# Values one step later, projection in one run, three halves for the exponentials, and moved bias loads and scales

## The diff under test

On TensorE the values and denominators of tile t-1 stand between blocks A and B of step t, and the projection of tile t-2 runs in one piece after the transposes. So that the probabilities can live a step longer there are three half buffers for them, in rotation; the third is the part of the bias buffer that holds the second half of `b_val`, which is loaded when the attention has nearly ended. The other bias loads are issued at steps 21 and 24, and the transpose of the first quantised tile is issued ahead of the last step's weight transposes. VectorE's order in a step becomes residual, layernorm statistics, first maxima, denominators, second maxima, scaled output, `place_m`; the totals and scales of the weights move into step 16, and ScalarE has an order of its own for that step.

```diff
--- before.py
+++ after.py
@@ -140,6 +140,12 @@
...
         pairs = (S, ST, TD)
+        late_bias = b_up[:, 1, 2 * D:].rearrange("p (g n) -> p g n", n=D)
+        PT_halves = (PT[:, 0:2, :], late_bias, PT[:, 2:4, :])
+        def probs(t, pair):
+            return PT_halves[(t.n * 2 + pair) % 3]
         Y2 = (Y, O)
@@ -215,10 +221,10 @@
...
                 load_k(t.ahead(4))
-                load_v(t.ahead(2))
                 used(t)
...
                     load_w(t.ahead(2), chunk)
+                load_v(t.ahead(2))
@@ -249,10 +255,11 @@
...
             straight(14, 16, between)
-            straight(16, 26, second_pass)
-            straight(26, 32, second_pass)
+            straight(16, 21, second_pass)
             sp.dma_start(b_up[:, 0, :], b_gate.unsqueeze(0).to_broadcast([P, HIDDEN])).then_inc(b_up_in, 16)
-            sp.dma_start(b_up[:, 1, :], b_val.unsqueeze(0).to_broadcast([P, HIDDEN])).then_inc(b_up_in, 16)
+            straight(21, 24, second_pass)
+            sp.dma_start(b_up[:, 1, 0:2 * D], b_val[0:2 * D].unsqueeze(0).to_broadcast([P, 2 * D])).then_inc(b_up_in, 16)
+            straight(24, 31, second_pass)
@@ -280,6 +287,9 @@
...
             straight(0, 1, turn_x)
+            sp.wait_ge(den_done, TILES - 1)
+            sp.dma_start(b_up[:, 1, 2 * D:], b_val[2 * D:].unsqueeze(0).to_broadcast([P, 2 * D])).then_inc(b_up_in, 16)
+            straight(31, 32, second_pass)
             straight(-1, 0, step2)
@@ -365,8 +375,8 @@
...
             def step(t):
+                ln(t.ahead(3))
                 low_o(t.ahead(-1))
-                ln(t.ahead(3))
@@ -408,8 +418,8 @@
...
                     act.wait_ge(shifted, t.n * 2 + pair + 1)
-                    wait(act, den_done, t.n)
-                    act.activation(PT[:, 2 * pair:2 * pair + 2, :], ST[:], ACT.Exp, scale=SCALE).then_inc(exp_done, 1)
+                    wait(act, den_done, t.n - 1 + pair)
+                    act.activation(probs(t, pair), ST[:], ACT.Exp, scale=SCALE).then_inc(exp_done, 1)
@@ -444,21 +454,31 @@
...
                 sum_abs(t, 1)
-                high_o(t.ahead(-1))
                 exps(t, 1)
...
                 sum_abs(t, 2)
+                high_o(t.ahead(-1))
+            def between(t):
+                exps(t, 0)
+                exps(t, 1)
+                place_k(t.ahead(2))
+                place_q(t.ahead(2))
+                high_o(t.ahead(-1))
+                for part in range(3):
+                    round_w(t, part)
+                signs(t)
...
                 round_w(t, 1)
-                high_o(t.ahead(-1))
                 exps(t, 1)
...
                 round_w(t, 2)
+                high_o(t.ahead(-1))
                 signs(t)
@@ -522,7 +542,8 @@
...
-            straight(16, 30, second_pass)
+            straight(16, 17, between)
+            straight(17, 30, second_pass)
             act.wait_ge(means_ready, 1)
@@ -597,26 +618,24 @@
...
                     for g in range(GROUPS):
-                        last = pe.matmul(O[rows(g), :], v_in[:, t.half, rows(g)], PT[:, g, :], start=True, stop=True)
+                        last = pe.matmul(O[rows(g), :], v_in[:, t.half, rows(g)], probs(t, g // 2)[:, g % 2, :], start=True, stop=True)
                     last.then_inc(pv_done, 1)
...
                     for g in range(GROUPS):
-                        last = pe.matmul(DEN[rows(g), :], ones[:, 0:HD], PT[:, g, :], start=True, stop=True)
+                        last = pe.matmul(DEN[rows(g), :], ones[:, 0:HD], probs(t, g // 2)[:, g % 2, :], start=True, stop=True)
                     last.then_inc(den_done, 1)
-            def project(t, heads):
-                if t.there():
-                    if heads[0] == 0:
-                        pe.wait_ge(ol_ready, t.n + 1)
-                        wait(pe, x_done, t.n)
-                    for hd in heads:
+            def project(t):
+                if t.there():
+                    pe.wait_ge(ol_ready, t.n + 1)
+                    wait(pe, x_done, t.n)
+                    for hd in range(PER_GROUP):
                         part = slice(hd * P, (hd + 1) * P)
...
                         last = pe.matmul(Y[:], oL[:, t.half, part], wcH[:, hd, :], start=False, stop=(hd == PER_GROUP - 1))
-                    if heads[-1] == PER_GROUP - 1:
-                        last.then_inc(wc_done, 1)
+                    last.then_inc(wc_done, 1)
@@ -629,7 +648,7 @@
...
                 less_maxima(t, 0)
-                project(t.ahead(-2), (0, 1))
+                values(t.ahead(-1))
                 weights(t)
@@ -637,9 +656,8 @@
...
                 turn_q(t.ahead(2))
-                project(t.ahead(-2), (2, 3))
+                project(t.ahead(-2))
                 turn_m(t.ahead(1))
-                values(t)
@@ -697,13 +715,14 @@
...
-            straight(30, 31, lambda t: project(t, (0, 1, 2, 3)))
+            straight(31, 32, values)
+            straight(30, 31, project)
             pe.wait_ge(w_turned, 32 * WCHUNKS // 2)
...
             straight(0, 1, lambda t: up(t, 1))
-            straight(31, 32, lambda t: project(t, (0, 1, 2, 3)))
+            straight(31, 32, project)
             pe.wait_ge(w_turned, 32 * WCHUNKS)
@@ -787,6 +806,9 @@
...
+            def nothing():
+                pass
             def weights_totals():
@@ -798,16 +820,18 @@
...
-            def step(t):
+            def step(t, totals=nothing, scales=nothing):
+                residual(t.ahead(-3))
+                totals()
+                ln_stats(t.ahead(3))
+                maxima(t.ahead(1), 1, 0)
                 turn_den(t.ahead(-1))
...
                 spread_rden(t.ahead(-1))
-                maxima(t.ahead(1), 1, 0)
-                scale_o(t.ahead(-1))
-                ln_stats(t.ahead(3))
+                scales()
                 maxima(t.ahead(1), 0, 1)
                 low_m(t.ahead(1))
-                residual(t.ahead(-2))
+                scale_o(t.ahead(-1))
                 place_m(t.ahead(1))
@@ -823,9 +847,8 @@
...
             straight(0, 16, step)
-            weights_totals()
-            weights_scales()
-            straight(16, 30, step)
+            straight(16, 17, lambda t: step(t, weights_totals, weights_scales))
+            straight(17, 30, step)
@@ -920,6 +943,7 @@
...
             straight(31, 32, step)
+            straight(29, 30, residual)
             straight(31, 32, turn_den)
@@ -927,7 +951,7 @@
...
             straight(1, 2, x_scale)
-            dve.wait_ge(b_up_in, 32)
+            dve.wait_ge(b_up_in, 48)
             dve.wait_ge(den_done, TILES)
```

## What the kernel has to compute

```python
# x: (32, 128, 512), ctx: (32, 128, 128); 16 heads of 32 in 4 groups of 4 heads, keys = values = ctx
def xattn(q, k, v, Wc, bc):
    scores = einsum('bghsd,bgtd->bghst', qh, kh) / sqrt(32)
    out = einsum('bghst,bgtd->bghsd', softmax(scores), vh)
    return out.reshape(b, s, 512) @ Wc.T + bc

def bit_linear(x, w, b):            # w as ternary signs times its mean, x as 8-bit steps of its row's peak
    gamma_x = clip(max(abs(x), -1), 1e-5);  x_dq = clip(round(x * 127 / gamma_x), -128, 127) * gamma_x / 127
    gamma_w = clip(mean(abs(w)), 1e-5);     w_dq = clip(round(w / gamma_w), -1, 1) * gamma_w
    return einsum('bsd,hd->bsh', x_dq, w_dq) + b

x = x + xattn(layernorm(x), ctx, ctx, Wc, bc)
g = layernorm(x)
x = x + bit_linear(silu(bit_linear(g, gate_w, gate_b)) * bit_linear(g, val_w, val_b), out_w, out_b)
```

## The kernel as it stood

| what | us |
|---|---|
| timed, median of 3 (range) | 664.78 (664.75 to 666.04) |
| profiled execution, its span | 666.68, 664.9 |
| busy in the span: TensorE, VectorE, ScalarE, GpSimd | 624.4, 544.5, 423.0, 394.1 |
| TensorE busy in 50 to 276, 276 to 310, 310 to 350, 350 to 665 us | 222.73, 27.99, 32.84, 306.91 |
| a step in the middle: block A starts at, next block A starts at | 208.77, 217.22 |
| in it: project 1 from, block B from, transposes from, project 2 from, `turn_m`, values from | 210.06, 211.65, 212.94, 213.46, 215.10, 215.37 |
| step 16: block A starts at, next block A starts at | 161.87, 174.99 |
| a projection in one run: first matmul at, last matmul at | 301.14, 303.76 |
| block B of step 30: its plain scores start at, the next matmul after the block at | 288.51, 289.60 |
| first quantised tile ready for its transpose (ScalarE L494) | 295.05 |
| bias loads issued (L254, L255) | 303.58, 304.20 |

### Profiler output for the unedited kernel

One profiled execution on the slowest core, in us unless ns is written; L12 is line 12 of the kernel. 1 busy time (PEld: TensorE's weight loads), 2 busy tenths in 40 slices (PEclk: granted clock), 3 DMA queues, 4 the chain that ended last, 5 costly groups with the idle time before them and its releaser, 6 DMA issues.

```text
span 664.9 us, 11797 instructions
## 1 busy us (share of the span) xinstructions
PE 624.4 (94%) x4050; PEld 330.3 (50%) x4050; DVE 544.5 (82%) x1002; ACT 423.0 (64%) x618; POOL 394.1 (59%) x363
## 2 busy tenths in 40 slices
PE   3889999999899999995889999999999999999995
PEld 3556666665566666652434444444444444444441
DVE  2578888886888888862789999999999999999981
ACT  2466666665677777793467676676766767667551
POOL 4334444444444444430587878888778887787770
PEclk9999999999899999997999999999999999999997
DMA  6244544454477797755034453454444444444432
GB/s 223 74 123 127 160 142 142 114 158 134 123 179 174 175 214 184 155 130 166 25 73 93 96 88 80 94 90 95 88 81 94 89 96 87 80 100 87 92 79 79
DMA packets 156298, 77.84 MB, mean 117 GB/s; under 512 B 114256, under 2 KB 138832, under 8 KB 155984
## 3 DMA queue, kind: packets, MB, share of 16 engines
q1 hardware_dynamic: 155568, 75.79, 47.8%
q10 hardware_dynamic: 672, 1.31, 0.6%
HBM read 41.42 MB, written 8.39 MB: 75 GB/s over the span
## 4 chain that ended last, share of the span: by engine, by line
PE 65%; DVE 21%; POOL 6%; issue 3%; DMA 3%; ACT 1%; SPq 1%; POOLq 0%; DVEq 0%
DVE PT L864 6%; PE S L566 6%; DVE w_in L864 6%; PE ST L682 6%; PE S L682 6%; POOL h L358 6%; PE TD L682 5%; PE O L692 5%; PE Y L615 5%; PE O L600 5%; PE ST L576 5%; PE Y L692 4%; PE TD L605 4%; PE Y L617 4%; PE Y L616 4%; DVE peak_c L871 3%
## 5 line engine op out<-in xcount | busy, mean ns | idle before, releaser
L358 POOL TENSOR_TENSOR h<-PT,w_in 128x1024 f32<-128x1024 f32 x64 | 151.3, 2365 | 52.2 <-ACT PT L500 26.7
L506 ACT ACTIVATE h<-h,quant_h 128x1024 f32<-128x1024 f32 x64 | 70.1, 1141 | 103.2 <-DVE quant_h L888 103.2
L326 POOL TENSOR_TENSOR oL<-h,oH 128x512 fp32r<-128x512 f32 x32 | 41.2, 1287 | 143.9 <-ACT oH L418 143.9
L412 ACT ACTIVATE PT<-ST 128x1024 f32<-128x1024 f32 x64 | 65.7, 1026 | 82.4 <-PE ST L583 80.9
L871 DVE TENSOR_REDUCE peak_c<-h 128x1 f32<-128x1024 f32 x64 | 77.7, 1215 | 15.9 <-POOL h L358 15.6
L682 PE MATMUL S<-w_up,xqT 128*128 128x512 bf16 x344 | 83.0, 385 | 8.1 <-DMA xqT<-k_side 8.1
L734 DVE TENSOR_REDUCE m<-S 128x8 f32<-128x1024 f32 x64 | 77.2, 1207 | 7.8 <-PE S L566 7.8
L682 PE MATMUL ST<-w_up,xqT 128*128 128x512 bf16 x344 | 81.4, 380 | 1.8 <-DVE PT L864 1.7
L566 PE MATMUL S<-kT,qT 32*128 32x128 f32 x1024 | 78.7, 294 | 4.4 <-DVE m L734 3.6
L682 PE MATMUL TD<-w_up,xqT 128*128 128x512 bf16 x336 | 79.4, 379 | 3.1 <-DVE PT L864 3.1
L500 ACT ACTIVATE PT<-PT 128x1024 f32<-128x1024 f32 x64 | 67.1, 1049 | 17.9 <-DVE PT L864 14.9
(11 more groups left out here) (96 smaller groups left out, 1228.8 us busy)
## 6 DMA issues: line engine op xcount, KB each, us to landing
h<-in_x SPq DMA_DIRECT2D x32, 256.0 KB, 2.9
w_in<-in_L_ffn_gate_w SPq DMA_DIRECT2D x32, 256.0 KB, 3.2
w_in<-in_L_ffn_val_w SPq DMA_DIRECT2D x32, 256.0 KB, 3.4
w_in<-in_L_ffn_out_w SPq DMA_DIRECT2D x32, 256.0 KB, 4.0
out<-y_out SPq DMA_DIRECT2D x32, 256.0 KB, 2.2
k_side<-in_ctx SPq DMA_DIRECT2D x32, 64.0 KB, 3.0
v_in<-in_ctx SPq DMA_DIRECT2D x32, 64.0 KB, 3.2
X<-in_L_xattn_Wc ACTq DMA_DIRECT2D x1, 1024.0 KB, 7.0
```

The lines of the kernel that those rows point to most:

```text
L358: pool.tensor_tensor(h[t.half][:, part, :], gate[:, part, :], val[:, part, :], ALU.mult).then_inc(h_ready, 1)
L506: act.activation(half_h, half_h, ACT.Identity, bias=ROUND, scale=quant_h[:, t.n % 4:t.n % 4 + 1]).then_inc(hr_ready, 1)
```

## A guess before measuring

TensorE was taken to set the attention's pace, with VectorE's new loop closing the changed step at 8.4 us. The sum 664.8 - 1 + 1 - 3.8 - 9.3 = 651.7 gave a forecast of 651 us, range 642 to 658.

## Measured

Run time went down by 2.5%.

The changed kernel takes 648.65 us (median of 4 runs, 646.57 to 650.79) against 665.19 us (4 runs), a ratio of 0.9750 with a 95% interval of 0.9725 to 0.9776: 16.5 us less. The prediction was 651 us, 642 to 658. The profiled execution of the changed kernel is the fastest of its four (646.57 us, span 644.6), and that of the kernel before took 666.68, so the two traces lie 20 us apart; the last 3.6 of that are not in the medians. One of the eleven executions of the kernel before that were timed beside the last experiment took 734.28 us at a lower granted clock and is left out of its ratio.

A forecast was written before the change was run, and what follows sets the result against it.

The forecast's parts named there:

- The main cause: Between the phases: first quantised tile's transpose, issued ahead of bias loads, lands before TensorE asks; 9.8 us saved.
- The clock term: First eight up matmuls after the wait between the phases: 3.57 us where later ones take 1.9, counted within 9.8 saved.
- Step 16: Attention step of 13.12 us, TensorE idle until maxima come; scales behind denominators leave about 0.9 us of it, 3.8 saved.
- The steps: Attention steps: TensorE's order without waits takes about 8.1 us, VectorE's loop closes at 8.4; 1 us saved overall.
- The 0.5 us for ScalarE's table load: Between the phases: ScalarE's table load perhaps gives back 0.5 us of the 9.8 saved.
- The 1 us that the early bias loads were to cost: Attention steps: bias loads now sharing the queue with the weights lose 1 us.
- The way to a slower kernel: Attention steps: VectorE's loop, with `place_m` before the scores, closes at 8.95 us; 15.5 lost, 667 us; slower 0.04.

The follow-up runs named there:

- the last experiment: Changed kernel with both the sync queue's part and the step-16 part put back, leaving the new order of the steps: 662.10 us, ratio 0.9954.

## Afterwards

### Why the prediction was right, point by point

**The main cause.** The kernel went from 665.19 to 648.65 us, and by both runs that tested it more than half of that is the order of transfers in the sync engine's one queue at the end of the attention. With the early bias loads and the early transpose alone, put into the kernel before, it took 655.98 us where the kernel before took 665.74 (9.7 us less), and the first up matmul followed the last projection without a wait; with that part alone taken out of the changed kernel it took 657.42 us, and TensorE again waited 6.94 us for the first transposed tile. In the kernel before that wait was 8.15 us: the tile was ready at 295.05, but its transpose was issued at 304.68, behind 2 MB of broadcast biases. Issued ahead of them, the transpose has landed by the time that TensorE asks.

**The clock term.** The prediction counted to the same gain 1.7 us for the slow matmuls behind the wait, and this held only at that place. The eight up matmuls behind the wait took 3.57 us at a granted clock of 0.50, the level of 1.2 GHz, after TensorE had stood idle; with the wait gone such a group takes 1.89 to 1.90 us there at 1.00, the level of 2.4 GHz, and it was slow again when the wait was put back. The Trainium skill, page "TensorE: Matmul & The Clock Gate", Part 1, says that the throttled clock is the default and that activity releases it; the trace agrees, with 0.50 right behind the idle stretch and 1.00 where the projection runs straight into the up matmuls. But the changed kernel pays for a slow stretch a little later, behind a wait of 2.34 us for VectorE (its timeline, and its busy times with the granted clock):

```profile
311.85 3.15 PE L700 MATMUL ST<-w_up,xqT 128*128 128x512 bf16 x8 [2.34 <-DVE PT L887]
314.79 2.38 PE L700 MATMUL TD<-w_up,xqT 128*128 128x512 bf16 x8
```

```profile
312.40:315.70 3.30, 3.30 (x10) 1.12 (x8) 3.23 (x9) 3.19 (x6) 2.37 (x2) 0.50 0.43 79
```

These two groups took 1.7 us more than at the full clock, and with the queue's part alone in the kernel before a group behind the same wait took 3.54 us. In the kernel before the waits of 1.72 and 3.15 us in that part of the phase were followed by groups of 1.90 us. So the 8 us of waiting were saved, and the slow matmuls were for the most part moved.

**Step 16.** The prediction took 3.8 us for it: the step was 13.18 us long because VectorE waited for TensorE to spread the weights' totals and TensorE then for VectorE's maxima. With the scales behind the denominators it is 9.14 us, 4.0 less in the traces; the step behind it grew from 8.38 to 8.73 us, so that 3.7 remain. With the totals and scales put back between steps 15 and 16 in the changed kernel, the step was 13.25 us again and the kernel took 652.80 us. The prediction told it as waiting alone; in that run 1.6 us of the 4.1 by which the step was longer were transposes and projection at a granted clock of 0.50 behind the wait.

**The steps.** The prediction said that TensorE's work would shrink to about 8.1 us a step but that VectorE's new loop would close at 8.4, so that the headline part of the change would bring 1 us. The loop measured 8.38 us from one `turn_m` (TensorE's transpose of the maxima) to the next: 0.31 to `place_m` (VectorE's step that puts them in their slots), 0.61 for it, 0.60 for the residual, 1.13 for the statistics, 1.28 for the maxima up to block B's scores, then 1.09, 0.53 and 2.83 on TensorE. That it is this loop and not TensorE's work was shown by moving one thing in the changed kernel: with VectorE's residual behind the first maxima the step fell to 8.00 us and the kernel to 641.47 us. The values one step later and the projection in one run therefore made room for 8.0 us, and most of it was given back at once, to a residual of 0.68 us that stands between the turned maxima and the next scores. With the new order alone the kernel took 662.10 us, 3.1 less than before.

**What the profile does not say by itself.** TensorE is busy 198.81 of 200 us in the changed kernel's steps, and the list of its waits there holds 1.1 us, all around step 16; yet 0.38 us of every step were to be had. While block B's plain scores wait for the maxima, its turned scores run alone instead of beside them, so that the wait shows only as an idle of the weight loads (0.28 us, released by the maxima) and as a late start of the plain scores (209.66 where the turned ones start at 209.08; with the residual moved, 202.42 and 202.40). The Trainium skill, page "Perfetto Trace Analysis", section "Identifying the Most-Contended Engine", warns that TensorE's matmul busy share doesn't tell how near it is to its limit; the trace agrees, with 198.81 and 198.01 us busy at steps of 8.39 and 8.00 us.

**Terms that were missed or mis-sized.** The forecast of 651 us came out 2.4 us too high (the sum gave 651.7), and this closeness is in part luck, since misses in both directions cancel: the slow matmuls that were moved and a wait at the last block B against gains at the start and in the steps. The start of the kernel was not in the sum: in the profiled pair the second step shrank from 10.60 to 6.85 us. Some 1.2 to 1.3 us of that is the new order: block B no longer follows block A at once and so no longer waits 1.1 us for the exponentials, and with the new order alone that step took 9.26 us, with the matmuls slow until 35.1 us, about as long as in the kernel before. The rest, about 2.5 us, goes with the clock: matmuls run at half pace from the start of the kernel, and they turned fast at 29.0 us in the profiled execution after and at 36.1 in the one before, so that values and denominators took 1.9 us instead of 3.6. This part was not there in every kernel with the change: with the totals and scales put back between steps 15 and 16, where nothing of the start differs, the matmuls turned fast at 35.4 us and the second step took 9.45 us. Whether a kernel's edits move this time or chance does was not tested. Nor was that last block B in the sum, which now waits 1.37 us for exponentials behind the quantising of the first tile. The steps other than 16 and the one behind it brought 2.6 us in the traces instead of 1. The 0.5 us for ScalarE's table load did not show: the load stands at 297.86, where TensorE runs without a wait. The 1 us that the early bias loads were to cost didn't show in the changed kernel's steps; in the kernel before with the queue's part alone two steps grew from 8.45 to 9.57 and 8.93 us, and in the changed kernel with the residual moved one took 8.69 instead of 8.00. Why these differ was not followed up. The terms measured apart (8.6 for the queue, 3.0 for step 16, 3.1 for the order) add up to 14.7 us of 16.5; by their intervals they hold to about 3.4, 2.6 and 1.2 us on either side, so the 1.8 us that are left need no further cause.

**The way to a slower kernel** that the prediction named, a loop of 8.95 us on VectorE, did not come: the loop's links were read from rows of the kernel before and none grew by more than 0.1 us.

### What to carry to other kernels

When an order is changed to make the busiest engine's work shorter, add up the new loop through the other engines from their rows before believing the shorter sum; here a loop of 8.38 us ate a floor of 8.00, and moving one instruction of another engine out of it was worth more than the reorder itself. A single queue that carries both bulk loads and the one small transfer that the next phase waits for should issue the small one first, and a wait of TensorE can cost, beyond its length, slow matmuls behind it: here 1.7 us behind 8.15, and as much behind one of 2.34, but nothing behind one of 3.15. TensorE's busy share can look full and its list of waits nearly empty while a step is too long: compare the length of the step with the sum of its parts.

### What was not expected of the hardware

At the start of the kernel matmuls ran at half pace in stretches for which the view lists a granted clock of 1.00. In the kernel before the eight value matmuls of tile 0 (L600) took 1.94 us, later ones 1.07; the timeline of them, and the busy times of the stretch:

```profile
30.97 1.94 PE L600 MATMUL O<-PT,v_in 128*32 128x512 f32 x8
...
41.45 1.07 PE L600 MATMUL O<-PT,v_in 128*32 128x512 f32 x8
```

```profile
30.00:34.00 4.00, 3.41 (x17) 0.78 (x17) 1.03 (x3) 1.06 (x3) 0.13 (x1) 1.00 0.36 88
```

The 1.00 in this row is not a measured level. The trace's first record of the clock begins at 36.09 us, with 1.00, and it is there that the matmuls turn fast (the same 32-row score matmul takes 0.42 us before and 0.27 after); for the time before it there is no record, and the view counts that as full clock. In the changed kernel's trace the first record begins at 29.04, and the matmuls turn fast there too. Over the seven profiled executions of this case the first record begins between 24.02 and 36.09 us. So at the start of a trace the duration of a known matmul tells the level, and the listed clock does not. Some of the spread of 4 us between the changed kernel's runs may come from here; with one profile of each kernel this is not shown.
